# Expert results scattered to token rows, read back in five pieces, output stored by two queues

## What was changed

The scratch tensor now has a row for each token, and spare rows behind them for slots that no token takes. The routing computes for each slot its home row (`home`: the token's index, or a spare row); token numbers start from 1 so that a slot with none is told by zero. GpSimd scatters each block's `yb` to the home rows, between its gathers; ScalarE no longer issues stores there. At the end SyncE reads the results back in token order, five pieces of two blocks, each as 112 and 13 rows. The output's 112 rows stay with SyncE, the 13 rows go out on ScalarE's queue. The first pair of ScalarE's block loop is unrolled; the other lines are counts of semaphores.

```diff
@@ -168,8 +168,10 @@
         nblk = const("nblk", [128, NE], F32)
         endb = const("endb", [128, NE], F32)
         tokid = const("tokid", [128, BLK], F32)
-        idxy = const("idxy", [128, BLK], I32)
         tok = const("tok", [128, SB], I32)
+        home = const("home", [128, SB], I32)
+        spare = const("spare", [128, SB], F32)
+        lost = const("lost", [128, SB], F32)
         expf = const("expf", [1, SB], F32)
         expi = const("expi", [1, SB], I32)
 
@@ -313,7 +315,9 @@
 
         xt_d = nc.dram_tensor("xt_scratch", (2, 128, K, N), F32).ap()
         xn2_d = nc.dram_tensor("xn2_scratch", (N, D), F32).ap()
-        y_d = nc.dram_tensor("expert_out_scratch", (SLOTS, D), BF16).ap()
+        y_d = nc.dram_tensor("expert_out_scratch", (N + SLOTS, D), BF16).ap()
+
+        out_b = out.rearrange("(b p) (h d) -> p b h d", p=P, h=2)
 
         def cols_by_k(w):
             return w.rearrange("(k p) n -> p k n", p=128)
...
@@ -616,11 +621,14 @@
                 for u in range(2):
                     n = i * 2 + 1 + u
                     load_up(n, 1 - u)
+            for i in range(2):
+                sp.wait_ge(s_ys[i], 16 * (SB // 2 + 1 - i))
+            for i in range(PAIRS):
+                for p0, p1 in ((0, 112), (112, P)):
+                    sp.dma_start(yg[p0:p1, 2 * i:2 * i + 2], blocks(y_d[0:N])[p0:p1, 2 * i:2 * i + 2]).then_inc(s_yg[i], 16)
             for b in range(BLK):
                 sp.wait_ge(s_fin, b + 1)
-                out_b = out.rearrange("(b p) (h d) -> p b h d", p=P, h=2)
                 sp.dma_start(out_b[0:112, b], x1[0:112, :, b]).then_inc(s_out, 16)
-                sp.dma_start(out_b[112:P, b], x1[112:P, :, b]).then_inc(s_out, 16)
             sp.wait_ge(s_out, 32 * BLK)
 
         @block.gpsimd
@@ -636,7 +644,8 @@
             nc.gpsimd.iota(k128[:], [[128, SB]], base=0, channel_multiplier=0, allow_small_or_imprecise_dtypes=True).then_inc(s_cst, 1)
             nc.gpsimd.iota(upto[:], [[1, SB]], base=0, channel_multiplier=0, allow_small_or_imprecise_dtypes=True).then_inc(s_cst, 1)
             nc.gpsimd.iota(down[:], [[-1, NE]], base=NE, channel_multiplier=0, allow_small_or_imprecise_dtypes=True).then_inc(s_cst, 1)
-            nc.gpsimd.iota(tokid[:], [[P, BLK]], base=0, channel_multiplier=1, allow_small_or_imprecise_dtypes=True).then_inc(s_cst, 1)
+            nc.gpsimd.iota(spare[:], [[128, SB]], base=N + 1, channel_multiplier=1, allow_small_or_imprecise_dtypes=True).then_inc(s_cst, 1)
+            nc.gpsimd.iota(tokid[:], [[P, BLK]], base=1, channel_multiplier=1, allow_small_or_imprecise_dtypes=True).then_inc(s_cst, 1)
             nc.gpsimd.memset(eps5[:], 1e-5).then_inc(s_cst, 1)
             nc.gpsimd.memset(pick[:], 0.0).then_inc(s_cst, 1)
             pool.wait_ge(c_pool, 2)
@@ -683,15 +692,19 @@
                     nc.gpsimd.indirect_dma_start(out=xg[:, n % 2, :], out_offset=None, in_=xn2_d,
                                                  in_offset=bass.IndirectOffsetOnAxis(ap=tok[:, n:n + 1], axis=0)).then_inc(s_g[n % 2], 16)
 
+            def scatter(n):
+                pool.wait_ge(s_yb, n + 1)
+                nc.gpsimd.indirect_dma_start(out=y_d, out_offset=bass.IndirectOffsetOnAxis(ap=home[:, n:n + 1], axis=0),
+                                             in_=yb[:, n % 2, :], in_offset=None).then_inc(s_ys[n % 2], 16)
+
             gather(0)
             gather(1)
+            pool.wait_ge(s_tok, 2)
             for n in range(SB):
                 gather(n + 2)
-            for i in range(2):
-                pool.wait_ge(s_ys[i], 16 * (SB // 2 + 2 - i))
-            for b in range(BLK):
-                nc.gpsimd.indirect_dma_start(out=yg[0:P, b, :], out_offset=None, in_=y_d,
-                                             in_offset=bass.IndirectOffsetOnAxis(ap=idxy[0:P, b:b + 1], axis=0)).then_inc(s_g[b // PAIRS], 16)
+                if n >= 1:
+                    scatter(n - 1)
+            scatter(SB - 1)
 
         @block.scalar
         def _(act):
...
@@ -968,15 +981,11 @@
 
             def expert_out(n, u, i):
                 act.wait_ge(s_y, n + 3)
-                act.wait_ge(s_ys[u], i * 16 + 16)
+                if not (isinstance(i, int) and i == 0):
+                    act.wait_ge(s_ys[u], i * 16)
                 for c in range(2):
                     ins = nc.scalar.activation(yb[:, u, HALF * c:HALF * c + HALF], bank(4 + c)[:, 0:HALF], ACT.Copy)
                 ins.then_inc(s_yb, 1)
-                act.wait_ge(s_yb, n + 1)
-                act.dma_start(y_d.rearrange("(b p) d -> p b d", p=128)[:, bass.ds(n, 1), :], yb[:, u:u + 1, :]).then_inc(s_ys[u], 16)
-
-            for i in range(2):
-                act.sem_inc(s_ys[i], 16)
 
             def expert_turn(n, u, i, rows=True, parts=True):
 
@@ -996,13 +1005,18 @@
             expert_hidden(0, 0)
             expert_parts(2, 0, 1)
             expert_turn(1, 1, 0)
-            with act.Fori(1, SB // 2 - 1) as i:
+            for u in range(2):
+                expert_turn(2 + u, u, 1)
+            with act.Fori(2, SB // 2 - 1) as i:
                 for u in range(2):
                     expert_turn(i * 2 + u, u, i)
             expert_turn(SB - 3, 0, SB // 2 - 1)
             expert_turn(SB - 2, 1, SB // 2 - 1, parts=False)
             expert_turn(SB - 1, 0, SB // 2, rows=False, parts=False)
             expert_out(SB - 1, 0, SB // 2)
+            for b in range(BLK):
+                act.wait_ge(s_fin, b + 1)
+                act.dma_start(out_b[112:P, b], x1[112:P, :, b]).then_inc(s_out, 16)
 
         @block.vector
         def _(dve):
...
@@ -1168,7 +1182,6 @@
                 chain(nc.vector.tensor_tensor(sume[0:P], sume[0:P], nblk[0:P].unsqueeze(1).to_broadcast(grid), ALU.add))
                 chain(nc.vector.tensor_tensor(sume[0:P], sume[0:P], onehot[0:P], ALU.mult))
                 chain(nc.vector.reduce_sum(pos[0:P], sume[0:P], X_AXIS))
-                chain(nc.vector.tensor_copy(idxy[0:P], pos[0:P]))
                 chain(nc.vector.tensor_tensor(cmpk[0:P], pos[0:P].unsqueeze(2).to_broadcast([P, BLK, SB - 1]),
                                               k128[0:P, 1:SB].unsqueeze(1).to_broadcast([P, BLK, SB - 1]), ALU.is_ge))
                 chain(nc.vector.reduce_sum(quo[0:P], cmpk[0:P], X_AXIS))
@@ -1180,7 +1193,10 @@
                                               quo[0:P].unsqueeze(2).to_broadcast([P, BLK, SB]), ALU.is_equal))
                 nc.vector.tensor_tensor(qtok[0:P], qtok[0:P], tokid[0:P].unsqueeze(2).to_broadcast([P, BLK, SB]), ALU.mult).then_inc(s_route, 1)
                 dve.wait_ge(s_tt, 1)
-                nc.vector.tensor_copy(tok[:], bank(7)[:, 0:SB]).then_inc(s_tok, 1)
+                nc.vector.tensor_scalar(tok[:], bank(7)[:, 0:SB], -1.0, 0.0, ALU.add, ALU.max).then_inc(s_tok, 1)
+
+                chain(nc.vector.scalar_tensor_tensor(out=lost[:], in0=bank(7)[:, 0:SB], scalar=0.0, in1=spare[:], op0=ALU.is_equal, op1=ALU.mult))
+                nc.vector.scalar_tensor_tensor(out=home[:], in0=bank(7)[:, 0:SB], scalar=-1.0, in1=lost[:], op0=ALU.add, op1=ALU.add).then_inc(s_tok, 1)
 
             def stabiliser():
 
@@ -1468,13 +1484,13 @@
             expert_turn(SB - 2, 1, parts=False)
             expert_turn(SB - 1, 0, rows=False, parts=False)
             for b in range(BLK):
-                dve.wait_ge(s_g[b // PAIRS], 16 * (len(range(b // PAIRS, SB, 2)) + PAIRS))
+                dve.wait_ge(s_yg[b // 2], 32)
                 nc.vector.scalar_tensor_tensor(out=x1[0:P, :, b], in0=yg[0:P, b].rearrange("p (h d) -> p h d", h=2), scalar=prob[0:P, b:b + 1], in1=x1[0:P, :, b],
                                                op0=ALU.mult, op1=ALU.add).then_inc(s_fin, 1)
 
         @block.tensor
         def _(pe):
-            pe.wait_ge(s_cst, 18)
+            pe.wait_ge(s_cst, 19)
             for b in range(BLK):
                 pe.wait_ge(s_xn, b + 1)
                 for i in range(2):
```

More of the change, by code:

```diff
@@ L459, in build @@
         s_fin = sem("s_fin")
+        s_yg = sems("s_yg", PAIRS)
         EXACT = "the limits are sums of group counts, each between one and EG, computed just before"
@@ L512, in _ @@
                     sp.dma_start(wraw[:, n], cols_by_k(w)[:, :, bass.ds(j * 128, 128)]).then_inc(s_wl, 16)
-            sp.wait_ge(s_cst, 18)
+            sp.wait_ge(s_cst, 19)
             sp.dma_start(rw[:], router_w.rearrange("(k p) e -> p k e", p=128)).then_inc(s_rw, 16)
@@ L702, in _ @@
             act.dma_start(tb[:], t.rearrange("(a n) -> a n", a=1).to_broadcast([128, 1])).then_inc(s_par, 16)
-            act.wait_ge(s_cst, 18)
+            act.wait_ge(s_cst, 19)
             def deviation(h):
@@ L1122, in _ @@
             dve.wait_ge(s_prd, PROJ_D)
-            dve.wait_ge(s_cst, 18)
+            dve.wait_ge(s_cst, 19)
             chain(nc.vector.memset(epsrow[:], 0.0))
```

## The computation

```python
def ffn(hidden_states, router_w, router_b, w1, w2, w3):
    route = softmax(hidden_states @ router_w + router_b)
    max_prob, max_ind = route.max(-1), route.argmax(-1)
    for e in range(8):
        mask = (max_ind == e)[:, None]
        xe = where(mask, x, 0)
        oe = (silu(xe @ w1[e]) * (xe @ w2[e])) @ w3[e]
        out = out + where(mask, oe, 0)
    return out.astype(bfloat16) * max_prob
...
x = x + ffn(layernorm(x), ...)
```

## Where the time went without the edit

| what | value |
|---|---|
| median of three runs | 1331.08 us |
| profiled execution, its own time | 1332.16 us |
| its span in the profile | 1330.4 us |
| busy share PE, DVE, ACT, POOL | 88%, 52%, 41%, 9% |
| chain that ended last: PE, DVE, ACT, DMA, POOL | 78%, 8%, 4%, 2%, 1% |
| first gather of `xg` | 1144.98 us |
| last store of `yb` issued, and its landing | 1295.22 us, 1.86 us later |
| last issue of an output store (its 13 rows) begins | 1327.01 us |

### Profiler output for the unedited kernel

The page is one execution under the profiler, slowest core; times in us unless marked ns, Lnnn a source line. Parts: engine busy times, 40 slices in busy tenths (PEclk is TensorE's granted clock), DMA queues, the critical chain, the costliest instruction groups (busy, mean ns, idle before and its releaser), DMA issues.

```text
span 1330.4 us, 20394 instructions
## 1 busy us (share of the span) xinstructions
PE 1174.9 (88%) x6820; PEld 960.7 (72%) x6820; DVE 694.0 (52%) x1301; ACT 545.4 (41%) x1168; POOL 121.9 (9%) x69
## 2 busy tenths in 40 slices
PE   2599999999999998998889998999999998499980
PEld 1387878787887886565548886788799997377750
DVE  5846253545345357887867777102053443555632
ACT  1334243434252446888882340123232321356640
POOL 1002020202001020000012130000000000122203
PEclk9699999999999998999999999899989998699995
DMA  6241010100100022021141220213020216768836
GB/s 166 87 181 37 0 35 0 35 0 1 36 0 0 1 72 82 24 70 62 27 143 58 86 69 0 84 30 108 5 93 0 92 42 229 233 217 277 272 110 174
DMA packets 85006, 107.70 MB, mean 81 GB/s; under 512 B 5310, under 2 KB 74500, under 8 KB 84697
## 3 DMA queue, kind: packets, MB, share of 16 engines
q1 hardware_dynamic: 76369, 80.92, 19.1%
q10 hardware_dynamic: 5624, 17.48, 3.4%
q0 software_dynamic: 2960, 8.62, 2.2%
HBM read 84.45 MB, written 22.54 MB: 80 GB/s over the span
## 4 chain that ended last, share of the span: by engine, by line
PE 78%; DVE 8%; issue 4%; ACT 4%; DMA 2%; SPq 1%; ACTq 1%; POOL 1%; DVEq 0%; POOLq 0%
PE PS L1526 15%; PE PS L1751 10%; PE PS L1789 9%; PE PS L1769 9%; PE PS L1714 5%; PE PS L1732 5%; PE PS L1603 4%; PE PS L1851 4%; PE PS L1553 3%; PE PS L1576 2%; PE PS L1593 2%; PE PS L1870 2%; DVE qbias L1263 1%; PE PS L1805 1%; PE PS L1519 1%
## 5 line engine op out<-in xcount | busy, mean ns | idle before, releaser
L1526 PE MATMUL PS<-XTh,wh 128*128 128x512 f32 (+1 forms) x324 | 121.4, 375 | 3.3 <-DVE wl L1116 3.3
L1351 DVE TENSOR_SCALAR ohk<-plus,ekey 128x500 bf16<-128x500 f16 x350 | 107.2, 344 | 26.3 <-PE PS L1732 18.9
L1526 PE MATMUL PS<-XTl,wh 128*128 128x512 f32 (+1 forms) x324 | 119.7, 369 | 0.0
L1526 PE MATMUL PS<-XTh,wl 128*128 128x512 f32 (+1 forms) x324 | 119.5, 369 | 0.0
L1732 PE MATMUL PS<-ohk,ohl 128*128 128x500 bf16 x350 | 88.1, 382 | 8.4 <-ACT ohl L883 4.0
L1789 PE MATMUL PS<-w2h,hth 128*125 128x384 f32 x240 | 83.0, 346 | 4.8 <-DVE htl L1398 4.8
L1441 DVE TENSOR_TENSOR w12l<-w12raw,w12h 128x1536 fp32r<-128x1536 f32 x34 | 58.3, 1754 | 47.3 <-ACT w12h L951 47.3
L1789 PE MATMUL PS<-w2l,hth 128*125 128x384 f32 x240 | 82.0, 342 | 0.0
L1789 PE MATMUL PS<-w2h,htl 128*125 128x384 f32 x240 | 82.0, 342 | 0.0
L883 ACT ACTIVATE ohl<-dist,ones 128x128 bf16<-128x128 bf16 x200 | 69.7, 393 | 20.1 <-PE PS L1732 18.9
L1732 PEld LDWEIGHTS PS<-ohk,ohl 128*128 128x128 bf16 x350 | 34.1, 97 | 59.9 <-DVE ohk L1351 36.0
(11 more groups left out here) (307 smaller groups left out, 2667.1 us busy)
## 6 DMA issues: line engine op xcount, KB each, us to landing
w12raw<-in_L_ffn_w_dram SPq DMA_DIRECT2D x34, 768.0 KB, 7.3
w1raw<-in_L_gnn_W_dram SPq DMA_DIRECT2D x12, 384.0 KB, 3.7
w2raw<-in_L_gnn_W_dram SPq DMA_DIRECT2D x8, 576.0 KB, 4.6
w3all<-in_L_ffn_w_dram ACTq DMA_DIRECT2D x1, 4608.0 KB, 23.7
xt_scratch<-XTh ACTq DMA_DIRECT2D x1, 3750.0 KB, 12.6
xt_scratch<-XTl ACTq DMA_DIRECT2D x1, 3750.0 KB, 21.8
res_scratch<-rows SPq DMA_DIRECT2D x10, 375.0 KB
msg<-in_x_dram SPq DMA_DIRECT2D x6, 625.0 KB
```

What stands on the lines that cost most here:

```text
L1351: nc.vector.tensor_scalar(ohk[:, u, :], plus[:, 0:BLK * DB], ekey[:, bass.ds(tile + u, 1)], float(-BLK * DB * b), ALU.subtract, ALU.is_equ ...
L1526: ins = nc.tensor.matmul(where[:, 0:c1 - c0], w[:, n, k, :], xt[:, k, c0:c1], start=(k == 0 and w is wh and xt is XTh), stop=(k == K - 1 a ...
```

## Measured

The kernel now needs 1.2% less time.

The changed kernel takes 1313.89 us (median of four runs, 1313.63 to 1314.46) against 1330.51 us before (four runs): a ratio of 0.9881, 95% interval 0.9861 to 0.9902, or 16.6 us less. That is 1.2%, clear of the noise but under 2%. The profiled execution took 1314.46 us, its span is 1312.7 us.

A forecast was written before the change was run, and what follows sets the result against it. The prediction took the tail to be bound by DMA latencies in sequence with no engine full, and the loop by nearly back-to-back TensorE. Saving 11 us in the tail and 3 in the loop gave 1317 us, range 1309 to 1326.

The forecast's parts named there:

- The tail's length: From the last result to the end: 24 us estimated after the change, against 35.2 before, so 11 us saved.
- the 3 us on top: Tail: adds, one issue and a landing would give 21 us, yet 24 was estimated, with no term given for the rest.
- a scatter lands about 4.1 us after issue: Start of the tail: the last result's scatter lands after 4.1 us, if it costs what a gather does.
- 5.8 MB read and written, at the 340 GB/s of the best slices, need 17 us: Tail: moving the read-back and output data takes 17 us from the first read on.
- SyncE then issues ten reads in about 8 us: Tail, after the scatter lands: ten read-back issues take about 8 us, by the store issues' 0.62 and 0.86.
- The second queue: End of the tail: after ten adds of about 9.5 us, only one issue and a 2.5 us landing remain.
- about 0.4 us in each of seven pairs, 3 us: Block loop: without its store issue, ScalarE's 0.68 us idle behind each `yb` copy shrinks, and 3 us come back.
- TensorE's wait for `xgl`: Block loop: TensorE waits 0.45 us in every second turn, at the end of the chain behind ScalarE's store issue.
- The fear of the gathers: Block loop, GpSimd: behind scatters, a gather starts some 5 us later and lands near 1254, needed at about 1255.
- The forecast's way to a slower kernel: Block loop: scatter and gather on one queue add 3 us per pair, 21 in seven: 1341 us; slower had chance 0.07.

## Looking back

### Why the prediction was right, and where its sizes were off

The forecast was 1317 us, 14 us less than before: 11 from the tail (what follows the last expert result) and 3 from the block loop. Measured were 1313.89 us and 16.6 us less. The causes were the two that were named; the sizes of several terms were off, and the tail's total came close in part by luck.

**Main cause: the read-back at the end.** Because the results already lie in token order, ten plain reads issued by SyncE in 4.28 us replace ten indirect gathers that GpSimd issues over some 15 us, about 1.5 us each. At 192 KB a gather that pace is 128 GB/s, and while the gathers run alone the profile shows some 100 to 160. With the read-back alone put back to gathers (in two groups) the kernel took 1326.0 us, 12.1 more. Gathers released pair by pair took 1321.58 us, so 7.7 us are the gathers themselves, issue and landing together; the rest, 4.4 us, is that VectorE waited for five gathers before it added the first. Releasing the plain pieces in two groups cost 2.9 us.

**The tail's length** was forecast as 24 us behind the last result, from 35.2; it is 22.6. The terms of the forecast, 4.1 us for the scatter's landing and 17 us of data from the first read on, come to 21; the 3 us on top had no row behind them, and they happened to cover two errors. The step "a scatter lands about 4.1 us after issue" was too long: the last one landed in 2.6 us, and the first read was issued 2.9 us after the last result's copy had ended (1290.15 to 1293.01 us). The step "5.8 MB read and written, at the 340 GB/s of the best slices, need 17 us" was too short: from the first read to the end it took 19.7 us, as the reads ran at 276 GB/s and only the stores, at 385, were faster than assumed. "SyncE then issues ten reads in about 8 us" was too long by nearly half (4.28 us; it had been taken from the issue times of the old stores), which does not show in a tail limited by the data. The scatter is not free: with the contiguous store on ScalarE the tail was 20.9 us, 1.7 shorter.

**The second queue** for the output was part of the forecast's path (one issue a block on each queue). With all stores back on SyncE the kernel took 1316.55 us in the median (1313.06 to 1317.94) and the tail 26.0 us instead of 22.6: SyncE needs about 1.5 us for the two issues of a block, the adds 0.94. Its gain seems to need the fast read-back: with the read-back by gathers, two queues and the scatter, the tail was 36.0 us, no shorter than before the change, although the first gather started only 1.0 us later behind the last result (3.2 us instead of 2.2). One queue with the gathers and the scatter was not tried. The parts of the tail therefore do not add up to its 12.7 us.

**The loop** was forecast to gain "about 0.4 us in each of seven pairs, 3 us", because ScalarE would no longer issue the store of its own result. The mechanism held: ScalarE neither waits for its own copy nor issues the store, the weight split behind it starts earlier, and TensorE stops waiting for VectorE. With that store put back on ScalarE the kernel took 1316.6 us, and the time from the first result to the last was 123.4 us, against 118.5 with the change and 123.8 before; in the five other runs, which left the store off ScalarE, the stretch from the first gather to the last result stayed at 143.4 to 144.4 us (143.7 with the change, 150.2 before). The size was off: a pair of turns went from 15.9 to 15.2 us, 0.7 and not 0.4. The forecast had read TensorE's wait for `xgl` off the matmul, 0.45 us; the weight load of that matmul shows 0.68 us, and by the starts of the matmuls it begins 0.82 us behind the one ahead of it before the change, and 0.14 behind it after. In the whole loop the weight loads waited 4.3 us for `xgl` before, and not at all after, so this one wait is most of the 5.3 us between 123.8 and 118.5. The last block gained another 0.6 us (4.75 us between the last two copies before, 4.17 after), which the sum left out.

Another 1.2 us of that stretch lie ahead of the first result, and they are not shown to come from the change. There the kernel before has eight matmuls that start some 0.43 us apart instead of 0.23 (1163.4 to 1166.8 us), at a granted clock of 0.68 between 1162 and 1166 us, a mix of 1.2 and 2.4 GHz; the changed kernel and the run with the store on ScalarE show 1.00 there. TensorE had been busy for 6.5 to 6.7 us of the 8 us ahead of that in all three. What set that clock was not tried.

**The fear of the gathers** came to nothing. The gathers of `xg` now stand behind the scatters on GpSimd, and the forecast had them land near 1254 us, just ahead of their use. They do start later, but they land sooner, 5.0 us after issue in the median of all 17 instead of 7.7 (8.2 in the four that the forecast went by), and scatters in 4.7; a gather issued at 1242.68 us that lands in 5.0 is there at 1247.7, and TensorE waits for none of them in the loop. The forecast's way to a slower kernel, scatter and gather delaying each other by 3 us in each pair of turns, therefore never opened. With the gathers issued ahead of the scatters they took 7.4 us to land in the loop and the time was 1313.16 us, no different.

### What to carry to other kernels

Where a permutation has to be undone, do it on the way out, block by block under the compute, so that the exposed end is a plain read: an indirect transfer costs its issue each time (about 1.5 us for 125 rows here), and at the end nothing hides it. Then look at what is left for issues and releases: a group of waits, or one queue with two issues for each add, was worth some 3 us each here, the queue only once the read-back could fill the DMA engines (with gathers and two queues the tail stayed at 36.0 us). A store issued by an engine that also computes on the critical chain costs that engine the wait for its own result, each turn: here 4.9 us over the loop.

### What was unexpected of the hardware

The stores at the end ran at 385 GB/s in the mean over 9.5 us (1301 to 1310.5 us), with the DMA engines over 0.9 busy, more than the best slice of the tail before (356 GB/s). The Trainium skill, page "DMA: Bandwidth & Descriptors", section "Specifications", has about 358 GB/s as the HBM limit of one core, as 716 GB/s of a stack divided by its two cores. The measurement, taken with one core running, is above that, and it decides here.

The issue of one gather of 128 rows took between 0.94 and 2.5 us. In the kernel before, the steady gathers began while VectorE was at its weight split and took 1.6 to 2.5 us; in the changed kernel they begin 0.1 us ahead of that split and take 0.97. It saved issue time on GpSimd (17.8 us for 17 gathers instead of 31.1) and nothing of the span that was measured: with the gathers issued early again the steady ones took 1.5 to 1.7 us, and the kernel was as fast.
